# The experts' outputs handed over by PSUM banks of two tiles instead of all four tiles at once

**Profiler page.** How to read it: one execution, slowest core, us unless ns; L and a number is a source line. 1 busy time by engine, 2 the same in 40 slices (tenths; PEclk the granted TensorE clock), 3 DMA queues, 4 the chain that set the end, 5 groups by cost and what they waited for, 6 DMA issues and landing times.

```text
span 1691.2 us, 32852 instructions
## 1 busy us (share of the span) xinstructions
PE 1594.4 (94%) x13274; PEld 1032.3 (61%) x13274; DVE 1186.7 (70%) x2537; ACT 904.3 (53%) x1329; POOL 173.4 (10%) x247
## 2 busy tenths in 40 slices
PE   3989999999999999999998999999999999999998
PEld 1534666556765576556775566655666557655666
DVE  6677776767676775868758678676767677586643
ACT  3216654466544655356553665446654566535654
POOL 2300111001300003001020010200120000300100
PEclk9999999999999999999999999999999999999999
DMA  4202001100201002010020100210010100200000
GB/s 159 70 13 64 2 16 52 48 2 2 54 14 48 1 1 66 1 48 1 1 67 1 49 2 3 65 33 17 2 46 21 48 2 1 67 1 11 1 11 10
DMA packets 25130, 47.29 MB, mean 28 GB/s; under 512 B 7410, under 2 KB 16946, under 8 KB 23700
## 3 DMA queue, kind: packets, MB, share of 16 engines
q1 hardware_dynamic: 15728, 27.85, 6.0%
q0 software_dynamic: 6144, 9.45, 2.4%
q10 hardware_dynamic: 3108, 7.91, 1.3%
HBM read 19.82 MB, written 6.29 MB: 15 GB/s over the span
## 4 chain that ended last, share of the span: by engine, by line
PE 67%; DVE 23%; ACT 4%; issue 3%; POOL 1%; DMA 1%; SPq 0%; DVEq 0%; ACTq 0%; POOLq 0%
PE ps L439 20%; PE ps L729 16%; PE ps L676 10%; DVE mx L1169 7%; PE ps L474 6%; DVE acc L1335 3%; PE ps L617 3%; DVE room L1351 3%; PE ps L523 2%; DVE norm_stats L1010 2%; PE ps L510 1%; PE ps L446 1%; ACT room L895 1%; PE ps L478 1%; DVE gn_st L1052 1%
## 5 line engine op out<-in xcount | busy, mean ns | idle before, releaser
L895 ACT ACTIVATE room<-ps,b_sb 128x512 f32<-128x512 f32 x384 | 263.3, 686 | 459.4 <-PE ps L439 459.3
L729 PE MATMUL ps<-wout_h,room 128*128 128x192 f16 x3072 | 459.5, 246 | 5.4 <-DVE acc L1335 5.4
L1351 DVE SCALAR_TENSOR_TENSOR room<-room 128x512 f16<-128x512 f32 x384 | 262.6, 687 | 179.3 <-ACT room L903 174.3
L729 PE MATMUL ps<-wout_l,room 128*128 128x192 f16 x1536 | 378.0, 246 | 0.0
L729 PEld LDWEIGHTS ps<-wout_h,room 128*128 128x128 f16 x3072 | 286.5, 98 | 45.8 <-DVE acc L1335 11.8
L875 ACT ACTIVATE room<-ps 128x1024 f32<-128x1024 f32 (+3 forms) x288 | 225.0, 811 | 157.5 <-PE ps L478 120.1
L1169 DVE TENSOR_REDUCE mx<-ps 128x2 f32<-128x1024 f32 (+3 forms) x288 | 264.2, 950 | 33.7 <-PE ps L621 18.1
L903 ACT ACTIVATE room<-room 128x512 f16<-128x512 f32 x384 | 241.9, 630 | 34.0 <-ACT room L895 0.4
L676 PE MATMUL ps<-room,v 128*64 128x512 f32 (+3 forms) x1152 | 232.6, 488 | 0.9 <-DVE o L1301 0.9
L617 PE MATMUL ps<-qk 96*128 96x512 f16 (+3 forms) x576 | 149.0, 328 | 33.2 <-DVE mx L1169 29.0
L729 PEld LDWEIGHTS ps<-wout_l,room 128*128 128x128 f16 x1536 | 150.4, 98 | 27.4 <-issue 0.3
(11 more groups left out here) (203 smaller groups left out, 2314.2 us busy)
## 6 DMA issues: line engine op xcount, KB each, us to landing
xc<-x_ch SPq DMA_DIRECT2D x8, 768.0 KB, 5.9
qk<-qk_all SPq DMA_DIRECT2D x96, 64.0 KB, 2.3
qk<-qk_all POOLq DMA_DIRECT2D x96, 64.0 KB, 2.5
out<-acc ACTq DMA_DIRECT2D x16, 384.0 KB, 2.5
xt<-x_tok SPq DMA_DIRECT2D x7, 768.0 KB, 7.1
qk<-qk_all POOLq DMA_DIRECT2D x96, 32.0 KB, 2.0
qk<-qk_all SPq DMA_DIRECT2D x96, 32.0 KB, 2.4
room<-w_in SPq DMA_DIRECT2D x2, 1024.0 KB, 8.7
```

The costliest lines, as they stand in the source:

```text
L729: mm = pe.matmul(dst, hid[:, s, tok], w[:, n, :], start=(k == 0 and m == 0 and t % 2 == 0), stop=False, skip_group_check=True)
L895: act.activation(h32[:, i % N_H, :], ps[:, H_BANK[i], :], ACT.Gelu, scale=1 / (U_SCALE * W_SCALE), bias=b1_sb[:, n:n + 1])\
L1351: V.scalar_tensor_tensor(out=h_l[:, s, :], in0=h32[:, s, :], scalar=A_SCALE, in1=h_h[:, s, :], op0=ALU.mult, op1=ALU.subtract)\
```

**Starting point.**

| what | value |
|---|---|
| time, median of 3 executions | 1693.17 us (1693.16 to 1693.79) |
| profiled execution | 1693.13 us, span 1691.2 us |
| TensorE products (PE) | 1594.4 us busy, 94% |
| VectorE (DVE) | 1186.7 us, 70% |
| ScalarE (ACT) | 904.3 us, 53% |
| output products, L729 | 459.5 + 378.0 us busy (4608 products) |
| additions to `acc`, L1335 | 88.9 us busy, 256 of 409 ns, 72.4 us idle before them |
| granted TensorE clock | 0.996 of full speed |

**Reference program.**

```python
def _L1_ffn_ref(x, gate_w, gate_b, w1, b1, w2, b2):
    ...
    h = jax.nn.gelu(jnp.einsum('bsd,edh->ebsh', x, w1) + b1[:, None, None, :], approximate=False)
    y = jnp.einsum('ebsh,ehd->ebsd', h, w2) + b2[:, None, None, :]
    out = jnp.einsum('bse,ebsd->bsd', masked, y)
    return out
```

**Modification.** There is one more semaphore. TensorE signals `y_half` after the second of an expert's four tiles, with bank 2 complete, and `f2_done` after the fourth, as before. VectorE waits for `y_half`, adds two tiles, waits for `f2_done`, and adds the other two. `y_used` now counts halves. TensorE waits for the old expert's first half before it starts the first tile of the next, and for the second half before the third tile.

```diff
--- before.py
+++ after.py
@@ -352,7 +352,8 @@
         h_hi = sem("h_hi", NB * CHUNKS)
         h_lo = sem("h_lo", NB * CHUNKS)
         f2_done = sem("f2_done", NB * CHUNKS)
-        y_used = sem("y_used", NB * EXPERTS)
+        y_half = sem("y_half", NB * EXPERTS)
+        y_used = sem("y_used", 2 * NB * EXPERTS)
         stored = sem("stored", 16 * NB)
 
 
@@ -718,10 +719,12 @@
                         if i == 0:
                             pe.wait_ge(gate_used, at(gate_used, img, 1))
                         else:
-                            pe.wait_ge(y_used, at(y_used, img, i // HC))
+                            pe.wait_ge(y_used, at(y_used, img, 2 * (i // HC) - 1))
                     pe.wait_ge(h_lo, at(h_lo, img, i + 1))
                     s = i % N_H
                     for t in range(TB):
+                        if k == 0 and i and t == TB // 2:
+                            pe.wait_ge(y_used, at(y_used, img, 2 * (i // HC)))
                         dst = ps[:, 2 + t // 2, (t % 2) * C:(t % 2 + 1) * C]
                         tok = slice(t * P, (t + 1) * P)
                         for m, (hid, w) in enumerate(((h_h, wout_h), (h_h, wout_l), (h_l, wout_h))):
@@ -733,6 +736,8 @@
 
                             mm = pe.matmul(dst, b2_ones[:, :], b2_sb[:, e * C:(e + 1) * C],
                                            start=False, stop=True, skip_group_check=True)
+                            if t == TB // 2 - 1:
+                                mm.then_inc(y_half, 1)
                     mm.then_inc(f2_done, 1)
 
                 aside = Aside(tail(img, 1, True))
@@ -836,7 +841,7 @@
                 rows_of_maxima(img, 0, 4)
 
             def store(img, b):
-                act.wait_ge(y_used, at(y_used, img, (b + 1) * EXPERTS))
+                act.wait_ge(y_used, at(y_used, img, 2 * (b + 1) * EXPERTS))
                 act.dma_start(out[img, :, b * TB:(b + 1) * TB, :], acc[:, b * TB:(b + 1) * TB, :])\
                    .then_inc(stored, 16)
 
@@ -1327,15 +1332,20 @@
                 def add_expert(y):
 
                     b, e = divmod(y, EXPERTS)
-                    dve.wait_ge(f2_done, at(f2_done, img, (y + 1) * HC))
-                    for t in range(TB):
-                        n = b * TB + t
-                        if y and t == 0:
-                            dve.wait_ge(y_used, at(y_used, img, y))
-                        ins = V.scalar_tensor_tensor(
-                            out=acc[:, n, :], in0=ps[:, 2 + t // 2, (t % 2) * C:(t % 2 + 1) * C],
-                            scalar=gate[:, n, e:e + 1], in1=acc[:, n, :], op0=ALU.mult, op1=ALU.add)
-                    ins.then_inc(y_used, 1)
+                    for half in range(2):
+
+                        if half == 0:
+                            dve.wait_ge(y_half, at(y_half, img, y + 1))
+                        else:
+                            dve.wait_ge(f2_done, at(f2_done, img, (y + 1) * HC))
+                        if y:
+                            dve.wait_ge(y_used, at(y_used, img, 2 * y - 1 + half))
+                        for t in range(half * TB // 2, (half + 1) * TB // 2):
+                            n = b * TB + t
+                            ins = V.scalar_tensor_tensor(
+                                out=acc[:, n, :], in0=ps[:, 2 + t // 2, (t % 2) * C:(t % 2 + 1) * C],
+                                scalar=gate[:, n, e:e + 1], in1=acc[:, n, :], op0=ALU.mult, op1=ALU.add)
+                        ins.then_inc(y_used, 1)
 
                 aside = Aside(tail(img, 1, True))
                 for i in range(NB * CHUNKS + F_LAG):
```

**Predicted.** The prediction took TensorE to bound the expert stage. Its terms, 7.4 (waits) + 0.7 (end) + 1 (elsewhere) - 1 (extra waits), gave 8.1 us saved: 1685.1 us, range 1681.5 to 1688.8.

**Effect.** Run time stayed within half a per cent, down by 0.47%.

| | before | after |
|---|---|---|
| median | 1693.16 us (6 executions, 1691.89 to 1696.42) | 1685.47 us (6 executions, 1684.81 to 1686.52) |
| profiled execution | 1693.13 us, span 1691.2 us | 1685.63 us, span 1683.8 us |

The ratio is 0.9953, with a 95% interval of 0.994 to 0.9966: 7.7 us faster.

A forecast was written before the change was run, and what follows sets the result against it.

The forecast's parts named there:

- TensorE's waits: Hand-overs between experts: all 13 TensorE waits for VectorE's additions go, 0.57 us each, 7.4 us.
- The end: Behind the last hand-over, where nothing hides the additions: 0.7 us more is saved.
- 1 us or so elsewhere: VectorE's 71.7 us of idling for TensorE mostly cost nothing; finishing earlier may save 1 us or so elsewhere.
- nothing is gained in the maxima stage: Maxima stage: VectorE comes to its additions without idling (at 509.00), so no gain there.
- The extra waits may cost 1 us: The added semaphore waits may cost 1 us over the run.
- the forecast's way to a slower kernel: Splitting breaks the additions' overlap at all 64 hand-overs: 16 us added, 8 saved, 1701 us; slower given 0.02.

**Why the forecast time held, and which of its terms did not.**

**The cause of the outcome.** The kernel became 7.7 us faster (1693.16 to 1685.47 us) because VectorE now reads an expert's first two tiles while TensorE writes the other two, so it ends its four additions 0.65 us earlier against the expert's last bias product. By the instruction times of the two traces this is worth 13.2 us, and new stretches at half the TensorE clock took 6.7 us of it back. The span of the profiled executions fell by 7.4 us: 13.2 less 4 times 1.68, plus 1.7 for a low stretch that only the kernel before had, less 0.8 for an expert stage that began later. That last term belongs to the single execution: in another kernel, whose program is that of the kernel before up to there, it was 2.5 us.

**TensorE's waits: right.** The forecast took 13 waits of 0.57 us, 7.4 us, to go entirely. They went: the row of 5.4 us of TensorE waiting for the additions is gone, the next expert's first twelve output products take 0.99 us in place of 1.16. The lead, by which the changed kernel is ahead at the same instruction, rises by 0.58 us behind the fifth expert of each image but the last and by 3.55 us over the last image, 7.6 us in all.

**The end: right.** The additions behind the last bias product were forecast to end 0.7 us sooner; it was 0.65 us.

**"1 us or so elsewhere": too small.** Images 0 to 6 each gained another 0.70 us, 4.9 us in all, behind experts where TensorE never waited for the additions. VectorE, freed earlier, was earlier with what follows in its order, and TensorE waited for that. Behind the fourth expert of image 1 it can be read step by step. Before, VectorE's additions, `room` (the low half of a hidden chunk), then `al` (the low half of the next image's projection input), and the weight load of TensorE that waited for `al`:

```profile
445.67 1.39 DVE L1335 SCALAR_TENSOR_TENSOR acc<-ps,gate,acc 128x192 f32<-128x192 f32 x4 [1.02 <-PE ps L734]
446.98 0.68 DVE L1351 SCALAR_TENSOR_TENSOR room<-room 128x512 f16<-128x512 f32 x1
447.57 1.22 DVE L1152 SCALAR_TENSOR_TENSOR al<-ps,ah 128x1024 f16<-128x1024 f32 x1
...
448.84 0.10 PEld L439 LDWEIGHTS ps<-ah,win_h 128*128 128x128 f16 x1 [0.47 <-DVE al L1152]
```

After:

```profile
442.49 1.40 DVE L1345 SCALAR_TENSOR_TENSOR acc<-ps,gate,acc 128x192 f32<-128x192 f32 x4 [0.36 <-PE ps L737]
443.81 0.68 DVE L1361 SCALAR_TENSOR_TENSOR room<-room 128x512 f16<-128x512 f32 x1
444.41 1.22 DVE L1157 SCALAR_TENSOR_TENSOR al<-ps,ah 128x1024 f16<-128x1024 f32 x1
```

Against the additions' last bias product (445.38 before, 442.87 after) `al` ends 0.65 us earlier, the weight load's 0.47 us of waiting is gone, and the lead rises by 0.16 to the end of the next expert. Two more waits of the kernel before, behind the first and the sixth expert of image 1, account for nearly all the rest:

```profile
394.50 0.10 PEld L439 LDWEIGHTS ps<-win_h,uh 128*128 128x128 f16 x1 [0.36 <-DVE ul L1213]
488.55 0.59 PE L617 MATMUL ps<-qk 96*128 96x512 f16 x2 [1.12 <-DVE mx L1169]
```

In the changed kernel the first, for `ul` (the low half of the experts' input), is gone, and the lead rises by 0.31; the second, for a row maximum, is 0.94 us, and the lead rises by 0.18. Together the three give 0.65 of the 0.70 us. I had counted what waits for the additions, and not what waits for VectorE's next steps. I had also written that nothing is gained in the maxima stage, which the sixth expert's 0.18 us contradicts. In a kernel with TensorE's half of the change alone, in which VectorE starts its additions no earlier, all three waits stayed and none of these steps was gained.

**"The extra waits may cost 1 us": no cost seen.** Four additions took 1.39 us before and 1.40 after, and the group's busy time went from 88.9 to 89.3 us. For the same reason the forecast's way to a slower kernel, in which the split breaks their overlap, did not happen. Reading one bank while the other is written slowed neither engine: an addition takes 412 ns (409 before) and the products keep their pace of 0.25 us for three. The Trainium skill, page "PSUM — Partial Sum Buffer", section "Summary: rules for kernel authors", advises reading PSUM in another bank than the one that a product writes, which the split at two tiles does; no run here shows what reading the same bank would do.

**The clock: not in the forecast at all.** In four images TensorE ran 3.4 us at 1.2 GHz (a granted clock of 0.50) in the last expert of the image, after waiting 1.49 us for the row maxima, and lost 1.68 us each time. That this is a cost by itself was shown by putting six products that nothing reads into that wait: the four stretches went and the changed kernel took 1679.94 us, while the same products did nothing for the kernel before (1694.29 us against 1693.88). The Trainium skill, page "TensorE: Matmul & The Clock Gate", section "A second HAM failure mode: psum-queue depth-cycling", says that short idle spells between groups of products can make the clock swing between its two levels. The trace agrees in that the clock fell to 0.50 after short waits, with TensorE busy 1.67 us of the 3.41 before it.

So the forecast of 1685.1 us came so near by luck, because errors cancelled: 3.9 us too little for VectorE's later steps (1 forecast, 4.9 measured), 1 us for a cost that is not there and 0.2 us too little for the waits, against 5.8 us net for the clock and the start (6.7 plus 0.8 less 1.7).

**Which half does it.** With those six products added, VectorE's early start alone took 1680.27 us, both halves 1679.94 us: the same. TensorE's early start alone took 1690.44 us. TensorE's side of the change is idle because the additions now end 1.02 us after the start of the last bias product, and TensorE comes to the next expert at 1.16 us, behind its hidden chunk.

**What stays open.** Why the clock fell in images 2 to 5 of the changed kernel, and not in images 1 and 6 with the same work, was not settled. The wait of 1.49 us is the same in all of them, and in images 1 to 6 of the kernel before, whose trace shows no fall there. How often the clock fell in executions without a trace is not shown, but all six of the changed kernel have a mean clock of 0.992.

**What to carry to other kernels.**

When one engine hands PSUM to another, let the reader begin at the first finished bank: the gain is not only the writer's wait, but also that all that follows in the reader's order comes earlier, so look for who waits for those steps. Before asking the writer to wait in parts as well, compare when the reader ends with when the writer comes back; here 1.02 us against 1.16, counted from the start of the last bias product, made that half needless. After a change of this size, read the granted clock by stretches: a lead over the kernel before that fell by the same amount in several images, where the instructions had not changed, was the clock here.

**What the runs showed of the hardware.**

The same gap can bring the low clock in one kernel and not in another. TensorE's wait of 1.49 us for the row maxima comes seven times in the kernel before and in the changed kernel; the clock fell behind it once in the trace of the one and four times in that of the other, and never once six unread products filled it. With the products, three low stretches came behind another gap in the kernel with TensorE's half alone, one in the kernel before, and none with both halves or with VectorE's half alone. One stretch cost 1.68 us behind an image's seventh expert and 1.36 us behind its sixth. Six unread products of 512 columns, 1.46 us in the timeline, were free in a wait of 1.49 us: the product behind them still waited 0.19 us for VectorE.
